# Two decoder layers on one core: the same steps in another walk

## What was changed

Only the text of `ORDER` differs; all 95 lines of it become 93 others. It names the same steps. The helpers, the steps and the rule that deals out the banks are as before. `a_load` of groups 0 to 3, 6 and 7 has no effect where it stands in the walk, since their loads are issued ahead of it. The first lines, the start of the first solves, a stretch of the last solves, and the end:

```diff
 ORDER = """
-a_y/0 a_y/1 a_load/0 s_a a_ga/0 a_ga/1 a_s0/0 a_km/0 a_km/1 a_kt/0 a_s0/1 a_err/0 a_kt/1 a_dots/0 a_y/2 a_y/3 a_err/1
-a_s0/2 a_dots/1 c_v/0 a_c/0 a_s0/3 a_ga/2 a_ga/3 s_m s_x a_y/6 a_s1/0 c_v/1 a_out/0 c_v/2 a_km/2 a_km/3 c_v/3 a_kt/2
+a_y/0 s_a a_ga/0 a_s0/0 a_y/1 a_km/0 a_kt/0 a_ga/1 a_err/0 a_km/1 a_s0/1 a_kt/1 a_dots/0 a_y/2 a_s0/2 a_y/3 a_c/0
+a_load/0 a_ga/2 c_v/0 c_v/1 a_err/1 a_s1/0 s_m a_ga/3 s_x a_km/2 a_s0/3 a_km/3 a_kt/2 a_dots/1 c_v/2 a_err/2 a_kt/3
...
-f_hid.0-1/3 f_e.0/2 b_ks/1 b_k2/1 f_e.1-4/2 b_fir.0/1 c_ft/7 f_d.0/2 b_ag/0 f_hid.5/2 b_sol/0 b_x.0/0 f_e.5/2
-b_x.1-2/0 f_d.1-4/2 f_mu/3 f_d.5/2 f_out/2 b_x.3/0 c_fa/7 f_hid.2/3 b_x.4/0 f_hid.3/3 b_q2/1 b_x.5/0 f_hid.4/3 b_x.6/0
+b_ag/0 b_sol/0 b_x.0-4/0 b_ks/1 b_x.5-6/0 c_nb/6 f_d.0-1/2 b_x.7/0 f_d.2-4/2 b_q2/1 f_mu/3 b_k2/1 f_d.5/2 b_ss/1
+b_fir.0/1 b_x.8/0 b_fir.1/1 f_out/2 b_x.9/0 f_cnt/3 b_x.10/0 c_fa/7 f_gl/3 b_vT/1 b_x.11/0 b_fir.2/1 b_x.12-13/0
...
-b_x.52/5 b_x.1-2/6 b_x.53/5 b_x.3/6 b_x.54/5 b_x.4-5/6 b_x.55/5 b_x.6/6 b_x.56/5 b_x.7/6 b_x.57/5 b_x.8/6 b_x.58/5
-b_x.9-10/6 b_x.59/5 b_x.11/6 b_x.60-61/5 b_fir.1/7 b_x.12/6 b_xo/5 b_rs/5 b_x.13-14/6 b_xt/5 b_x.15-19/6 b_rl/5
-b_p.2/4 b_vT/7 b_x.20-23/6 b_gg/7 b_x.24-27/6 b_fir.2-3/7 b_u.3/4 b_x.28-30/6 b_kk/7 b_x.31-35/6 b_at/4 b_x.36/6
+b_x.54/5 b_fir.2/7 b_x.1-2/6 b_x.55/5 b_x.3-4/6 b_x.56/5 b_x.5-6/6 b_x.57/5 b_x.7-8/6 b_x.58/5 b_x.9/6 b_x.59/5
+b_x.10/6 b_x.60-61/5 b_x.11-14/6 b_xo/5 b_x.15/6 b_u.2/4 b_x.16-17/6 b_rs/5 b_x.18-31/6 b_fir.3/7 b_xt/5 b_p.2/4
+b_x.32/6 b_kk/7 b_x.33-34/6 b_at/4 b_x.35/6 b_u.3/4 b_rl/5 b_u.0/5 b_us/4 b_x.36-43/6 b_p.0/5 b_o/4 b_x.44-47/6 b_ag/7
...
-g_lg/7 g_wd/7 g_d.7-8/6 g_b6/6 g_b6/7 g_d.9/5 g_d.9/6 g_e3/5 g_st/5 g_b7/6 g_e2/6 g_e0/6 g_e1/6 g_e3/6 g_na/5 g_out/4
-g_out/5 g_d.4/7 g_e0/7 g_d.5/7 g_e1/7 g_h.7/7 g_d.6/7 g_h.8-9/7 g_st/6 g_b7/7 g_e2/7 g_d.7-9/7 g_e3/7 g_na/6 g_st/7
-g_na/7 g_out/6 g_out/7
+g_na/5 g_out/5 g_d.4/7 g_d.7/6 g_e0/7 g_h.9/6 g_e1/6 g_d.8/6 g_d.5/7 g_e1/7 g_h.7/7 g_d.6/7 g_h.8/7 g_b7/7 g_d.9/6
+g_e2/7 g_h.9/7 g_e3/6 g_d.7-8/7 g_st/6 g_na/6 g_out/6 g_d.9/7 g_e3/7 g_st/7 g_na/7 g_out/7
 """
```

More of the change, by code:

```diff
@@ L38 @@
 ORDER = """
-a_y/0 a_y/1 a_load/0 s_a a_ga/0 a_ga/1 a_s0/0 a_km/0 a_km/1 a_kt/0 a_s0/1 a_err/0 a_kt/1 a_dots/0 a_y/2 a_y/3 a_err/1
-a_s0/2 a_dots/1 c_v/0 a_c/0 a_s0/3 a_ga/2 a_ga/3 s_m s_x a_y/6 a_s1/0 c_v/1 a_out/0 c_v/2 a_km/2 a_km/3 c_v/3 a_kt/2
-a_c/1 a_s0/6 a_y/7 a_kt/3 a_err/2 a_err/3 a_s1/1 a_dots/2 a_na/0 s_f s_b1 a_out/1 a_dots/3 a_ga/6 x_tr/0 a_s0/7 x_v/0
-a_ga/7 a_c/2 x_q/0 a_km/6 a_km/7 a_na/1 c_v/6 x_sc/0 a_s1/2 x_tr/1 s_b2 x_q/1 x_ex/0 a_out/2 x_sc/1 a_c/3 x_v/1 x_pT/0
-x_ex/1 x_pv/0 a_na/2 x_pT/1 s_y s_g1 a_kt/6 x_na/0 x_pv/1 a_s1/3 x_hF/0 x_tr/2 a_err/6 a_dots/6 x_na/1 c_q/0 a_kt/7
@@ L44 @@
[L44 to L53, removed]
@@ L54 @@
-f_lt/2 b_tr/1 f_mu/2 f_hid.0-1/2 c_pT/7 f_hid.2/2 c_pv/7 b_k/1 c_hF/6 b_v/1 c_nb/3 c_w1/6 c_na/7 f_cnt/2 f_hid.3-4/2
-f_tr/3 c_hF/7 c_ft/6 b_vs/1 b_q/1 f_lg/3 f_gl/2 c_fa/6 b_qs/1 b_fir.3/0 b_sh/1 b_ez/1 b_kk/0 f_lt/3 c_w1/7 f_gw/2
-f_hid.0-1/3 f_e.0/2 b_ks/1 b_k2/1 f_e.1-4/2 b_fir.0/1 c_ft/7 f_d.0/2 b_ag/0 f_hid.5/2 b_sol/0 b_x.0/0 f_e.5/2
-b_x.1-2/0 f_d.1-4/2 f_mu/3 f_d.5/2 f_out/2 b_x.3/0 c_fa/7 f_hid.2/3 b_x.4/0 f_hid.3/3 b_q2/1 b_x.5/0 f_hid.4/3 b_x.6/0
-f_cnt/3 b_x.7-11/0 f_na/2 b_vT/1 b_x.12/0 b_ss/1 f_gl/3 b_qn/1 b_x.13-19/0 f_hid.5/3 b_fir.1/1 b_x.20-22/0 b_tr/2
@@ L59 @@
[L59 to L93, removed]
@@ L94 @@
-g_b1/3 f_mu/5 f_hid.5/4 f_e.5/4 f_lg/6 f_d.0/4 g_d.1/3 g_h.4/3 g_d.2/3 g_b2/3 f_lt/6 f_d.1-2/4 g_d.3/3 f_d.3-4/4
-g_wd/3 f_cnt/5 f_gl/5 f_mu/6 g_b3.0/3 g_h.5/3 f_d.5/4 g_b3.1/3 f_out/4 f_hid.2/7 f_hid.0-2/5 f_gw/5 g_b4/3 f_na/4
-b_tr/4 f_cnt/6 f_gl/6 f_e.0/5 f_hid.3-4/7 f_hid.3/5 f_e.1-2/5 g_b5/3 b_v/4 b_vs/4 b_sh/4 b_ez/4 g_d.4-5/3 g_e0/3
-f_e.3/5 g_e1/3 f_hid.4/5 f_e.4/5 f_hid.5/5 f_e.5/5 f_lg/7 f_gw/6 b_k/4 g_b6/3 f_lt/7 g_h.6/3 f_e.0/6 g_h.7-8/3
-f_d.0-1/5 f_e.1/6 b_ks/4 f_e.2/6 g_d.6/3 b_k2/4 f_mu/7 b_q/4 b_qs/4 b_q2/4 f_e.3-5/6 f_d.2-4/5 g_na/2 f_d.5/5 f_d.0/6
@@ L99 @@
-g_d.7/3 f_d.1-2/6 f_out/5 g_h.9/3 b_ss/4 g_out/1 g_d.8/3 f_cnt/7 f_na/5 f_d.3-5/6 g_b7/3 b_qn/4 b_gg/4 g_d.9/3 g_e2/3
-g_e3/3 b_tr/5 f_gl/7 b_fir.0/4 g_out/2 b_q/5 b_vT/4 b_v/5 b_vs/5 f_out/6 g_st/3 b_k/5 b_fir.1-2/4 f_gw/7 f_na/6
-b_fir.3/4 b_sh/5 b_tr/6 b_ez/5 f_e.0-3/7 b_ks/5 b_q/6 b_kk/4 b_v/6 f_d.0-2/7 f_hid.5/7 f_e.4-5/7 b_k/6 b_ag/4 b_qs/5
-f_d.3-5/7 f_out/7 b_sol/4 b_x.0-1/4 b_q2/5 b_k2/5 b_x.2-4/4 b_vs/6 b_x.5-7/4 b_ks/6 b_fir.0/5 b_x.8/4 b_k2/6 b_sh/6
-b_ez/6 b_x.9-24/4 b_qs/6 b_q2/6 b_x.25-28/4 b_ss/5 b_fir.1/5 b_ss/6 b_x.29/4 f_na/7 g_na/3 b_vT/5 g_out/3 b_x.30-36/4
@@ L104 @@
-b_qn/5 b_x.37-38/4 b_qn/6 b_x.39/4 b_gg/5 b_x.40-42/4 b_vT/6 b_fir.2-3/5 b_kk/5 b_ag/5 b_fir.0/6 b_x.43-61/4 b_xo/4
-b_rs/4 b_tr/7 b_v/7 b_q/7 b_k/7 b_qs/7 b_q2/7 b_sol/5 b_x.0-5/5 b_gg/6 b_xt/4 b_x.6/5 b_ks/7 b_x.7/5 b_vs/7 b_x.8-16/5
-b_fir.1-3/6 b_k2/7 b_x.17-18/5 b_kk/6 b_x.19-20/5 b_rl/4 b_u.0/4 b_x.21-25/5 b_p.0/4 b_ss/7 b_x.26-33/5 b_u.1/4 b_sh/7
-b_ez/7 b_x.34-40/5 b_fir.0/7 b_p.1/4 b_x.41-44/5 b_qn/7 b_x.45/5 b_ag/6 b_x.46/5 b_u.2/4 b_x.47-51/5 b_sol/6 b_x.0/6
-b_x.52/5 b_x.1-2/6 b_x.53/5 b_x.3/6 b_x.54/5 b_x.4-5/6 b_x.55/5 b_x.6/6 b_x.56/5 b_x.7/6 b_x.57/5 b_x.8/6 b_x.58/5
@@ L109 @@
-b_x.9-10/6 b_x.59/5 b_x.11/6 b_x.60-61/5 b_fir.1/7 b_x.12/6 b_xo/5 b_rs/5 b_x.13-14/6 b_xt/5 b_x.15-19/6 b_rl/5
-b_p.2/4 b_vT/7 b_x.20-23/6 b_gg/7 b_x.24-27/6 b_fir.2-3/7 b_u.3/4 b_x.28-30/6 b_kk/7 b_x.31-35/6 b_at/4 b_x.36/6
-b_us/4 b_x.37-40/6 b_u.0/5 b_x.41-43/6 b_o/4 b_x.44-47/6 b_p.0/5 b_x.48/6 b_oT/4 b_x.49/6 b_ag/7 b_u.1/5 b_x.50/6
-b_sol/7 b_x.0/7 b_x.51/6 b_x.1-2/7 b_x.52/6 b_x.3/7 b_x.53/6 b_x.4/7 b_p.1/5 b_x.5/7 b_x.54/6 b_x.6/7 b_x.55/6
-b_x.7-10/7 b_x.56/6 b_x.11/7 b_x.57/6 b_x.12/7 b_x.58/6 b_x.13/7 b_x.59/6 b_x.14/7 b_x.60/6 b_x.15-16/7 b_x.61/6
@@ L114 @@
-b_x.17/7 b_xo/6 b_oF/4 b_x.18-21/7 b_rs/6 b_x.22-25/7 b_u.2/5 b_x.26-30/7 b_r.0/4 b_p.2/5 b_x.31/7 b_xt/6 b_rl/6
-b_x.32-34/7 b_at/5 b_x.35/7 b_u.3/5 b_x.36-41/7 b_r.1/4 b_x.42/7 b_us/5 b_x.43-44/7 b_u.0/6 b_o/5 b_x.45-48/7 b_p.0/6
-b_x.49-52/7 b_u.1/6 b_x.53/7 b_oT/5 b_x.54-55/7 b_lg/4 b_p.1/6 b_x.56-59/7 b_lt/4 b_x.60/7 b_oF/5 b_x.61/7 b_xo/7
-b_w/4 b_mx.0/4 b_rs/7 b_u.2/6 b_xt/7 b_mx.1-3/4 b_ac/4 b_rl/7 b_r.0/5 b_p.2/6 b_ms/4 b_at/6 b_r.1/5 b_u.0/7 b_u.3/6
-b_lg/5 b_on/4 b_us/6 b_lt/5 b_p.0/7 b_w/5 b_nF/4 b_o/6 b_u.1/7 b_wo/4 y_k/4 b_p.1/7 b_mx.0/5 b_oT/6 b_u.2/7 y_v/4
@@ L119 @@
-b_mx.1/5 b_na/4 b_p.2/7 b_oF/6 b_mx.2-3/5 y_tr/4 b_ac/5 b_u.3/7 b_at/7 y_q/4 b_r.0/6 b_us/7 b_ms/5 y_sc/4 y_ex/4
-b_r.1/6 y_pT/4 b_o/7 b_lg/6 b_on/5 b_nF/5 b_oT/7 b_lt/6 y_pv/4 b_oF/7 b_w/6 y_na/4 b_mx.0-1/6 y_k/5 b_mx.2/6 b_r.0/7
-b_mx.3/6 b_ac/6 b_ms/6 b_wo/5 b_on/6 b_r.1/7 g_tr/4 y_k/6 y_v/5 y_v/6 b_nF/6 b_lg/7 g_h.0-1/4 g_b0/4 b_wo/6 b_na/5
-y_tr/5 g_h.2/4 g_d.0/4 b_lt/7 g_b1/4 y_q/5 g_h.3/4 g_d.1/4 b_na/6 g_lg/4 g_wd/4 y_sc/5 b_w/7 b_mx.0/7 y_ex/5 g_b2/4
-g_h.4/4 g_d.2/4 g_h.5/4 b_mx.1-2/7 g_d.3/4 y_pT/5 g_b3.0/4 y_tr/6 b_mx.3/7 g_b3.1/4 y_q/6 b_ac/7 b_ms/7 g_b4/4 y_sc/6
@@ L124 @@
-y_ex/6 b_on/7 y_pv/5 g_d.4/4 g_h.6/4 g_d.5/4 g_h.7-8/4 g_b5/4 y_k/7 b_nF/7 g_e0/4 g_d.6-8/4 b_wo/7 y_v/7 y_na/5 g_tr/5
-y_pT/6 g_b6/4 b_na/7 g_b0/5 y_pv/6 g_h.9/4 g_h.0-1/5 g_b1/5 y_tr/7 y_na/6 g_h.2/5 g_d.0/5 g_h.3/5 g_d.1/5 g_h.4/5
-y_q/7 g_b2/5 g_tr/6 g_d.2/5 y_sc/7 y_ex/7 g_lg/5 g_d.9/4 g_b3.0/5 g_wd/5 g_b0/6 y_pT/7 g_h.0/6 y_pv/7 g_b7/4 g_h.5/5
-g_e1/4 g_d.3/5 g_h.6/5 g_e2/4 y_na/7 g_d.4/5 g_h.7/5 g_d.5/5 g_e3/4 g_st/4 g_d.6/5 g_e0/5 g_e1/5 g_tr/7 g_b3.1/5
-g_b4/5 g_b0/7 g_b1/6 g_h.1-2/6 g_h.0/7 g_b1/7 g_h.1-2/7 g_h.8/5 g_na/4 g_b2/6 g_b2/7 g_lg/6 g_d.0/6 g_h.3/6 g_d.0/7
@@ L129 @@
-g_h.3/7 g_d.1/7 g_d.1/6 g_b3.0/6 g_d.2-3/7 g_h.4-5/7 g_b3.1/6 g_b4/6 g_b5/5 g_b6/5 g_b3.0-1/7 g_b4/7 g_wd/6 g_d.2-3/6
-g_h.4-5/6 g_h.6/7 g_h.6/6 g_d.4/6 g_b5/6 g_b5/7 g_h.7/6 g_d.7-8/5 g_d.5/6 g_h.9/5 g_d.6/6 g_h.8-9/6 g_b7/5 g_e2/5
-g_lg/7 g_wd/7 g_d.7-8/6 g_b6/6 g_b6/7 g_d.9/5 g_d.9/6 g_e3/5 g_st/5 g_b7/6 g_e2/6 g_e0/6 g_e1/6 g_e3/6 g_na/5 g_out/4
-g_out/5 g_d.4/7 g_e0/7 g_d.5/7 g_e1/7 g_h.7/7 g_d.6/7 g_h.8-9/7 g_st/6 g_b7/7 g_e2/7 g_d.7-9/7 g_e3/7 g_na/6 g_st/7
-g_na/7 g_out/6 g_out/7
+a_y/0 s_a a_ga/0 a_s0/0 a_y/1 a_km/0 a_kt/0 a_ga/1 a_err/0 a_km/1 a_s0/1 a_kt/1 a_dots/0 a_y/2 a_s0/2 a_y/3 a_c/0
@@ new lines @@
+a_load/0 a_ga/2 c_v/0 c_v/1 a_err/1 a_s1/0 s_m a_ga/3 s_x a_km/2 a_s0/3 a_km/3 a_kt/2 a_dots/1 c_v/2 a_err/2 a_kt/3
+a_y/6 a_out/0 a_y/7 a_c/1 c_v/3 a_s1/1 a_dots/2 a_na/0 a_err/3 a_out/1 a_dots/3 a_ga/6 a_ga/7 x_tr/0 a_s0/6 s_f a_c/2
+a_s0/7 x_q/0 a_km/6 x_v/0 c_v/6 c_v/7 a_na/1 s_b1 x_sc/0 a_s1/2 x_tr/1 a_kt/6 s_b2 x_q/1 x_ex/0 a_out/2 x_sc/1 x_v/1
+x_pT/0 x_ex/1 x_pv/0 a_km/7 a_c/3 a_na/2 x_pT/1 s_y s_g1 x_na/0 a_s1/3 x_pv/1 x_hF/0 x_tr/2 a_err/6 c_q/0 a_dots/6
+x_na/1 a_kt/7 x_q/2 a_err/7 x_v/2 c_sc/0 c_ex/0 x_sc/2 s_g2 a_out/3 x_hF/1 c_pT/0 x_ex/2 a_na/3 c_pv/0 a_dots/7 c_q/1
@@ new lines @@
+c_na/0 a_c/6 x_pT/2 x_tr/3 c_sc/1 c_hF/0 c_w1/0 c_ex/1 x_q/3 x_pv/2 c_ft/0 a_s1/6 a_load/1 a_load/2 s_g3 x_na/2 c_pT/1
```

(9 more changed lines are left out.)

70 lines of the change are left out of this document (added).

## The computation

```python
x = ln(x + L0_attn(x))        # memory matrix updated once per chunk of 64 tokens, then a 2-layer value net
x = ln(x + L0_xattn(x, ctx))  # self-attention, cross-attention, one relu layer, own layer norms
x = ln(x + L0_ffn(x))         # 8 routed experts with a capacity, and one shared expert
x = ln(x + L1_attn(x))        # short convolutions, chunkwise delta rule, 4 FIR paths, router
x = ln(x + L1_xattn(x, ctx))  # cross-attention
x = ln(x + L1_ffn(x))         # top 2 of 4 experts of four different kinds

# within L1_attn, for each sequence, head and chunk of 32 tokens:
T   = eye + tril(kb @ k.T, -1)
inv = solve_triangular(T, eye)          # the steps b_x in the kernel
u, w = inv @ v, inv @ kb
# chunks in turn: u_adj = u - w @ S;  o = q @ S + att @ u_adj;  S = S + k.T @ u_adj   (b_u, b_p, b_o)
```

## Baseline

| | |
|---|---|
| median of 3 runs | 1006.45 us (1005.59 to 1011.67) |
| profiled execution, own time | 1009.33 us |
| profiled execution, span | 1007.5 us |
| mean granted TensorE clock | 0.963 |
| busy: TensorE matmul (PE) | 934.0 us, 93% |
| busy: VectorE (DVE) | 742.4 us, 74% |
| busy: ScalarE (ACT) | 648.8 us, 64% |
| busy: GpSimd (POOL) | 336.2 us, 33% |
| chain that ended last, by engine | PE 58%, DVE 26%, ACT 8%, POOL 4%, issue 3% |

### Its profile

The page is one execution under the profiler, slowest core; times in us unless marked ns, Lnnn a source line. Parts: engine busy times, 40 slices in busy tenths (PEclk is TensorE's granted clock), DMA queues, the critical chain, the costliest instruction groups (busy, mean ns, idle before and its releaser), DMA issues.

```text
span 1007.5 us, 22013 instructions
## 1 busy us (share of the span) xinstructions
PE 934.0 (93%) x7958; PEld 595.9 (59%) x7958; DVE 742.4 (74%) x2882; ACT 648.8 (64%) x1477; POOL 336.2 (33%) x720
## 2 busy tenths in 40 slices
...
GB/s 310 171 1 1 2 1 11 43 80 6 113 119 75 44 74 12 44 11 22 1 12 9 3 1 1 63 22 122 88 105 66 67 23 10 11 11 1 11 1 32
DMA packets 77692, 45.44 MB, mean 45 GB/s; under 512 B 53008, under 2 KB 68880, under 8 KB 77328
## 3 DMA queue, kind: packets, MB, share of 16 engines
...
## 4 chain that ended last, share of the span: by engine, by line
PE 58%; DVE 26%; ACT 8%; POOL 4%; issue 3%; DMA 1%; SPq 0%; POOLq 0%; ACTq 0%; DVEq 0%
PE psum L1103 7%; PE psum L560 5%; DVE sol_t L1595 4%; DVE pool L1590 4%; PE psum L922 4%; PE psum L996 4%; PE psum L1093 4%; PE psum L861 3%; DVE pool L1533 3%; ACT pool L1825 3%; PE psum L1087 2%; PE psum L1089 2%; PE psum L833 2%; PE psum L835 2%; PE psum L569 2%
## 5 line engine op out<-in xcount | busy, mean ns | idle before, releaser
L1811 ACT ACTIVATE pool<-psum 128x512 f32<-128x512 f32 x144 | 83.3, 595 | 60.0 <-PE psum L922 24.4
L1825 ACT ACTIVATE pool<-pool,small 128x128 f32<-128x128 f32 x224 | 92.0, 488 | 36.6 <-POOL small L2192 36.5
L2187 POOL TENSOR_SCALAR small<-small 128x4 f32<-128x4 f32 x88 | 23.6, 268 | 248.7 <-DVE small L1175 246.4
L922 PE MATMUL psum<-pool,firw 128*32 128x512 f32 (+7 forms) x960 | 105.5, 585 | 0.0
L560 PE MATMUL psum<-sb_const,pool 128*128 128x128 f32 x672 | 99.7, 284 | 4.3 <-ACT pool L1892 1.4
L560 PEld LDWEIGHTS psum<-sb_const,pool 128*128 128x128 f32 x672 | 79.2, 146 | 33.6 <-issue 21.9
L2190 POOL TENSOR_TENSOR small<-small,minus_half 128x4 f32<-128x4 f32 x88 | 92.7, 1053 | 7.3
L996 PE MATMUL psum<-pool,sb_l1a 128*128 128x512 f32 x192 | 91.0, 627 | 0.0
L1103 PEld LDWEIGHTS psum<-sb_l1f,pool 128*128 128x128 f32 x640 | 77.6, 192 | 12.5 <-issue 10.8
L1103 PE MATMUL psum<-sb_l1f,pool 128*128 128x128 f32 x640 | 82.9, 278 | 0.0
L1406 DVE TENSOR_TENSOR pool<-pool,psum 128x512 f32<-128x512 f32 x80 | 52.7, 681 | 38.0 <-ACT pool L2097 20.8
...
## 6 DMA issues: line engine op xcount, KB each, us to landing
...
```

Source lines behind the costliest of these rows:

```text
L922: m = e.matmul(b4(f.ap)[32 * c:32 * c + 32, :, 4 * kg:], firw[:, col, :], vsh[:, c, :, 0:P - 4 * kg], start=n == 0, stop=n == len(kgs) - 1)
L1811: e.activation(slot(g, i), f.ap, ACT.Copy).then_inc(f.emptied, 1)
L1825: m = e.activation(dst[:, part(b)], src[:, part(b)], ACT.Identity, bias=v["nm"][:, b:b + 1], scale=v["r"][:, b:b + 1])
```

## Measured

Run time stayed within half a per cent, down by 0.36%.

| | before | after |
|---|---|---|
| median | 1008.41 us (20 runs) | 1005.40 us (20 runs) |
| lowest to highest | 1005.59 to 1012.97 | 1000.96 to 1008.90 |
| span of the profiled execution | 1007.5 us | 1004.1 us |
| busy: TensorE, VectorE, ScalarE | 934.0, 742.4, 648.8 us | 932.3, 742.6, 650.3 us |
| mean granted TensorE clock | 0.963 | 0.959 |

The ratio is 0.9964, with a 95% interval of 0.9951 to 0.9977: faster by 3.6 us, with 2.3 to 4.9 us inside the interval (each times 1007). Single runs of either kernel spread over 7 us, so the time of one execution says little here.

The account below looks back on a forecast made before the run. The prediction took TensorE to bound the kernel, with its 934 us of work staying and only idle time and clock share movable. Its terms summed as 1006.5-2-2-1 = 1001.5 us, range 986 to 1017 us.

Parts of the forecast that it names:

- The head: First 100 us: s_a, a_ga/0 and a_s0/0 fill TensorE's 1.9 us wait for the second group's input; 2 us off.
- The solve stages: 300 to 400 and 700 to 800 us: b_u and b_p move only by some steps; 2 us off for both together.
- The rival in the prediction: Solve stages' 32.4 us of idle grow by half: 1022 us, about 1018 with head's gain; slower by over 1%: 0.17.
- The busy middle: 400 to 700 us: TensorE busy 297.4 of 300 us, its work stays; no term of the sum.
- The end: Tail: group 6's last normalization and store come ahead of the last matmuls, though off the end's chain before; 1 us off.

## Review

### Why the prediction was right in its total and wrong in its terms

The forecast was 1001.5 us, 5 us under the 1006.5 us that was known, as the sum of 2 us in the head, 2 us in the two solve stages and 1 us at the end, with 54% for a change within 1%. The measured ratio is 0.9964 (0.9951 to 0.9977), 3.6 us less. That the total is near is luck: no term came true for its reason, the head gave more than its term, and the solve stages and the end gave none of theirs.

**The main cause of the outcome** is the order of the first steps, the short chains of the memory sublayer while the weights still load. The old walk with the new order in its first 159 of 1799 steps takes 0.9963 of the time before, as much as the whole change gains; with it in the first 50 steps alone 0.9973. Where the lead arose it stayed: 6.2 us at the first step of the triangular solves and 5.7 us at the end in that trace. The two middle pieces work against each other: the new order of steps 160 to 701, timed alone, costs 3.8 us (1.0038), and that of steps 702 to 1183 gives 1.4 us (0.9986, not clear of 1). The four pieces don't quite make up the whole: their ratios multiply to 0.9985, 1.5 us, as against the 3.6 us of the whole change. With 1.3 to 1.9 us of uncertainty in each of the four that can be noise; whether the pieces act on each other was not tested.

**The head, 2 us by filling TensorE's wait of 1.9 us for the second group's input.** Sign right, size low (3.7 us, interval 2.1 to 5.4 us), and the step that failed is the reason. With that exchange alone in the old walk (s_a, a_ga/0 and a_s0/0 ahead of a_y/1) the ratio is 0.9999: TensorE's second wait for the input is gone, and its next wait, for VectorE, grows from 0.9 to 2.4 us. The gap was not filled to any use by work of the same chain of short steps run ahead of its partner. Nor did idle time fall elsewhere in the head. What differs in the traces is how long TensorE ran at half clock. At the start of step x_sc/7, in group 7's self-attention, all ten kernels have done the same steps, and the same 723 matmuls are in every trace:

| order of the first 159 steps | clock first at full, us | half clock in the first 50 us | start of x_sc/7, us | TensorE idle until then, us |
|---|---|---|---|---|
| old, four traces | 12.7, 21.5, 21.8, 31.5 | 26.3, 31.7, 32.1, 34.9 | 130.2, 130.8, 131.4, 132.1 | 19.6, 18.4, 19.1, 18.5 |
| new, three traces | 12.4, 10.8, 11.2 | 15.8, 21.1, 24.9 | 124.8, 127.3, 129.0 | 18.5, 18.4, 18.5 |
| new in the first 50 steps | 11.7 | 25.3 | 129.5 | 18.6 |
| old with the exchange | 26.6 | 26.6 | 128.4 | 17.9 |
| new with a_y/1 put back to second place | 20.1 | 20.1 | 126.2 | 18.7 |

With the new order x_sc/7 starts at 127.0 us on average and with the old one at 131.1 us, 4.1 us earlier, which is near the timed gain of 3.7 us. Idle time gives 0.4 us of it. The rest is the same matmuls in less time, as the clock was at half for 20.6 us and not 31.3 us; 10.7 us at half clock instead of full cost 5.3 us at most. Within one order too, more half clock goes with a later x_sc/7. The clock also fell again between 38 and 50 us in all four old heads, where TensorE has work without a break, and in the new ones only before 29 us, where it waits for loads and short steps. The before's and the after's own rows show that second fall, first of the old walk and then of the new one:

```profile
12.50:25.00 12.50, 10.76 (x57) 6.93 (x49) 5.46 (x33) 7.36 (x31) 6.59 (x23) 1.00 1.08 375
...
37.50:50.00 12.50, 12.30 (x72) 11.16 (x73) 5.74 (x37) 4.93 (x18) 9.69 (x29) 0.59 0.01 1
```

```profile
12.50:25.00 12.50, 10.92 (x52) 6.94 (x53) 4.59 (x24) 6.03 (x30) 8.36 (x25) 0.59 1.07 376
...
37.50:50.00 12.50, 12.16 (x113) 10.91 (x114) 7.27 (x36) 7.47 (x22) 10.60 (x31) 1.00 0.01 1
```

The Trainium skill ("TensorE: Matmul & The Clock Gate", Part 1) says that the halved clock is the default and that TensorE's activity releases it, and that the number of slow matmuls at a start differs from run to run of one kernel. The traces agree with the halved start and with the spread: the first matmuls are at half clock in all ten, and the old head alone gives rises from 12.7 to 31.5 us. That the order of the small steps governs the clock was not isolated. One execution of each kernel was traced and no kernel held the clock fixed. The exchange alone had only 26.6 us of half clock in its trace and reached x_sc/7 at 128.4 us, and yet was not faster when timed. What was shown is the place of the gain, and that the lead in the traces is time at full clock; why the new order gets it is not shown.

**The solve stages, 2 us less through b_u and b_p.** Wrong. In the second stage the time from the first to the last step of the solves is 98.2 us before and 97.9 us after, and with steps 1184 to 1799 alone new the ratio is 0.9998. Moving the steps moved the waits about and did not end them. Of the two waits that the term named, TensorE's for the b_u blocks that ScalarE copies grew from 6.3 to 8.2 us, and that for VectorE's attention tiles fell from 5.1 to 0.6 us; its idle time between 700 and 800 us was 16.6 and is 16.5 us. After:

```profile
PE psum L948 <- ACT pool L2036: 8.2, 6, 3.6
PE psum L896 <- issue: 2.3, 1, 2.3
...
PE psum L978 <- DVE pool L1625: 0.6, 1, 0.6
```

The first stage is set by when its first step can start: from the first to the last of the solves it took 122.7 to 122.9 us with either order of steps 160 to 701 when that stretch or the head alone was changed. In the whole new walk it took 124.6 us in the one trace, which had 6.9 us at half clock in the middle of it (246.3 to 253.2 us). The new order starts the solves later, with one more product each of f_hid and f_e (the first layer's experts) ahead of them on VectorE, 1.6 us of a delay of 3.9 us. Another 1.2 us lay ahead of the changed stretch and was chance, and the last 1.1 us was not traced to a step. The rival in the prediction, solve stages that grow by 16 us of idle time, didn't happen either; its 1018 us is not its own sum, as 1006.5 and 16 less the head's 2 us are about 1020 us. Whether putting steps 160 to 701 back improves the new walk stays open: 0.9958 as against 0.9964, with intervals of 0.18 and 0.13 points.

**The busy middle, 0 us.** The prediction held only idle time and clock for movable and gave the stretch from 400 to 700 us nothing. TensorE's idle time there falls from 2.6 to 1.0 us, and 1.5 us of that is one wait for ScalarE's Gelu that six steps instead of three now cover. This term was missed, though its timed size is barely outside the noise.

**The end, 1 us.** Wrong: from the last step of the solves to the end are 208.8 us before and 208.7 us after. The prediction said itself that group 6's last normalization was off the end's chain, and then took 1 us for it.
